# A second attention that loops over halves of the query heads, with the first half's scaling, splitting and output projection inside the loop and three banks for turning

## The chip, the cores and the metric

One Trainium2 chip with 8 cores. Each core runs the same program on one of eight batch rows; nothing passes between the cores. The metric is the device time of the slowest core in microseconds. A core has five engines with an instruction queue each: PE (TensorE, matrix products), ACT (ScalarE), DVE (VectorE), POOL (GpSimd) and SP (SyncE, which issues most transfers). Each works through its queue in order, and waits on semaphores that the others raise. In the profile PEld is TensorE's loading of weights.

## The reference

For each batch row, x has 112 rows of 512 columns and ctx has 375 rows of 512. Four steps follow one another:

```python
x = x + cross_attention(layer_norm(x), ctx)        # 16 heads of 128, one more key and value from a bias
x = x + cross_attention(layer_norm(x), ctx)        # other weights
x = x + gelu(layer_norm(x) @ w_fc1 + b) @ w_fc2 + b
# the second model's attention: 32 query heads of 16 that share 8 key heads
q = (x @ Wq + bq).reshape(b, l, 8, 4, 16)
k = (ctx @ Wk + bk).reshape(b, s, 8, 16);  v = (ctx @ Wv + bv).reshape(b, s, 8, 16)
attn = softmax(q . k / sqrt(16) + mask)
x = layer_norm((attn @ v).reshape(b, l, 512) @ Wo + bo + x)
```

## The kernel before

Products are taken in three passes: each operand is split into an upper part and a residual of a type that TensorE reads fast, and upper x upper, upper x residual and residual x upper are added up. ScalarE makes the upper parts, VectorE or POOL the residuals.

The attentions of the first model and its feed-forward part take the first 285 us or so and are not touched by the change. After them stands the second model's attention, the "second attention" here.

Its queries: the 512 columns are projected as two halves of 256 (`queries1`, L1111), VectorE adds the bias row (L1621), TensorE turns the result (`queries1_turn`, L1126), ScalarE and VectorE split it (L742, L1625). The columns lie so that j (0 to 3, the query head within a group) is the outer index: half 0 holds j = 0, 1, half 1 holds j = 2, 3. `pick_pair` (L1139) spreads one pair of key heads c (0 to 3) over 128 rows with two products, and `picked_out` (L745, L1628) copies it out. There are six picks: for c = 0 and 1 by halves of j, for c = 2 and 3 whole.

The loop: eight units k, one for each key head, with four items each (the four j). For an item TensorE takes the scores (`scores1`, L1157, three banks in rotation), VectorE adds the mask and takes the row maximum (`masked`, L1632; the trace shows a custom operation and a read of its accumulator), ScalarE takes the exponential and its row sum (`exps1`, L749). Of a unit, three tiles of 448 columns are turned (`probs1_turn`, L1180, four transposes each) into one of four banks (`t1_ps`, L251) and copied out (`probs1_out`) by ScalarE (tile 0 of every unit, tile 2 of units 3 and 7) or VectorE (the others). A turn waits until the tile four before it is copied out. In the queues, scores and masked passes run two units ahead of the turns. 16 tile buffers hold turned probabilities; two of them are `hT` and `wide`.

`heads1_out` (L1195) multiplies turned probabilities by the values into one bank, for 448 columns, 32 output rows for each of four key heads side by side. Half 0 of it (units 0 to 3) stands in the loop at units 4 and 5, half 1 behind the loop.

Behind the loop: VectorE inverts the row sums and widens them (L1667, L1669), TensorE turns them (L1242), ScalarE copies them (L781), `heads1_out(1, t)`, VectorE scales (L1681), ScalarE and VectorE split (L785, L1686), TensorE projects the output in 24 products of 256 columns, half of the columns after the other (L1259), VectorE adds each half to x (L1694) and takes its statistics (L1696), and normalises (L1699 to L1708, with a power on POOL, L381). SyncE sends the two halves out (L353).

Of the kernel before, what the change touches and what calls it, by code (L numbers as in the profile page):

```python
# [9 lines left out]
ACT = mybir.ActivationFunctionType  # L10
# [21 lines left out]
ORDER = [2 * p + a for a in range(2) for p in range(PAIRS)]  # L32
# [47 lines left out]
PT_TILES = 16  # L80
PT_EARLY = 14
RAW_FREE = 4 * D
assert BLOCK["LO", 0] % RAW == 0
WHOLE = 2
PICKED = [(0, 0), (1, 0), (0, 1), (1, 1), (2, WHOLE), (3, WHOLE)]
QH_ACT = [(0, 0), (1, 1), (3, WHOLE)]
QH_DVE = [(1, 0), (0, 1), (2, WHOLE)]
PICK_COLS = [slice(0, 2), slice(2, 4), slice(0, 4)]

PT_ACT = [(k, t) for k in range(KV) for t in range(NT) if t == 0 or t == 2 and k % 4 == 3]  # L90
PT_DVE = [(k, t) for k in range(KV) for t in range(NT) if (k, t) not in PT_ACT]


def pt_tile(k, t):

    n = NT * k + t
    return n if n < PT_TILES else (n - PT_TILES) % J * NT + (n - PT_TILES) // J


def pt_free(k, t):  # L100

    return max(0, (NT * k + t - PT_TILES) // J + 1)

# [57 lines left out]
def build(nc, x_d, first_d, mask_d, w_d, wv_d, par_d, pick_d, rows_d, qrow_d, vrow_d, gb_d, out_d):  # L161
    st = ExitStack()
    with st:
# [74 lines left out]
        for i, home in ((2, hT), (5, wide)):  # L238
            pT1.insert(i, home[:, :, :].rearrange("p j q -> p (j q)"))
        pT1 += [raw_flat[:, i * J * S:(i + 1) * J * S] for i in range(PT_TILES - PT_EARLY)]  # L240
# [6 lines left out]
        q1_out = (proj[NUMBER["Q1", 0, 0] % 3], proj[(NUMBER["Q1", 0, 0] + 1) % 3])  # L247
        y1_ps = (y_ps, s_ps[1])
        v1_ps = (s_ps[1][:, 0:P], o_ps[:, 0:P], o_ps[:, P:2 * P])
        s1_ps = (s_ps[0], s_ps[1], y_ps)  # L250
        t1_ps = (proj[0], proj[1], proj[2], t_ps)  # L251
# [21 lines left out]
         hb_lo, wv_lo, g_hi, g_lo, max1_done, pt1_dve, z1_inv, z_wide, o_norm, fin, k1_lo, qh_dve, half_stats) = (  # L273
            sem(n) for n in ("w_lo", "ctx_lo", "proj_out", "max_done", "z_inv", "p_norm", "pt_lo", "o_add", "o_lo",                              "q_lo", "y_add", "ln_step", "hn_out", "ht_dve", "hb_lo", "wv_lo", "g_hi", "g_lo", "max1_done",
                             "pt1_dve", "z1_inv", "z_wide", "o_norm", "fin",
                             "k1_lo", "qh_dve", "half_stats"))

        consts, pool_step, kbias, k_col, root, bo_add, pads, w_lo_pool, last_hi = (
            sem(n) for n in ("consts", "pool_step", "kbias", "k_col", "root", "bo_add", "pads", "w_lo_pool", "last_hi"))
# [11 lines left out]
        def pick_out_ps(c, part):  # L291
            n, cols = PICKED.index((c, part)) % TB, PICK_COLS[part]
            return t1_ps[n][:, 0:(cols.stop - cols.start) * S].rearrange("p (j q) -> p j q", q=S)
# [17 lines left out]
        def _(sp):  # L311
# [38 lines left out]
            for half in range(2):  # L350
                cols = slice(half * D // 2, (half + 1) * D // 2)
                sp.wait_ge(fin, half + 2)
                sp.dma_start(out_d[:, cols], x_sb[:, cols]).then_inc(out_stored, 16)  # L353
# [4 lines left out]
        def _(pool):  # L358
# [111 lines left out]
        def _(act):  # L470
# [269 lines left out]
            for half in range(2):  # L740
# [4 lines left out]
            def picked_out(c, part):  # L745
                act.wait_ge(pick_mm, PICKED.index((c, part)) + 1)
                act.activation(qh_all[:, c, PICK_COLS[part]], pick_out_ps(c, part), ACT.Copy).then_inc(qh_act, 1)

            def exps1(k, js):  # L749
                for j in js:  # L750
                    act.wait_ge(max1_done, J * k + j + 1)
                    i = k % PS * J + j
                    act.activation(p_sb[:, i, 0:T], p_sb[:, i, 0:T], ACT.Exp, bias=nmax1[:, i:i + 1], scale=-1.0,
                                   accum_out=zsum1[:, j, ORDER[k]:ORDER[k] + 1]).then_inc(exp1, 1)

# [1030 lines left out]
```

## Time and profile before

| | |
|---|---|
| time of the runs shown | 337.3 us, the median of 3 (335.91 to 339.89) |
| the profiled execution's own time | 335.39 us |
| its span on the slowest core (core 7) | 332.7 us |
| spans of the cores | 329.9 to 332.7 us |
| mean granted clock of TensorE | 0.989 to 0.998 of full speed |
| busy over the span: PE, DVE, ACT, POOL | 92%, 74%, 63%, 41% |

The span runs from the first to the last instruction on a core; the time holds some 2.7 us more. All rows below are of core 7, with times from the start of its span. Shares over the whole span say little about the stretch that the change touches, which is the last 45 us.

### The profile page before, as it was taken

The numbers are of one execution on the slowest core, as the hardware profiler recorded it, in microseconds if no ns is written. First come the engines' busy times: TensorE is split into PE (matmuls) and PEld (weight loads), VectorE is DVE, ScalarE is ACT, GpSimd is POOL, SyncE is SP. The second block draws the span as 40 slices with busy tenths as digits, with TensorE's granted clock in tenths as the row PEclk, the third lists the DMA queues.
The fourth block names the chain that finished last, engine by engine and source line by source line (L and its number), as shares of the span: only waits on it lengthen the run. The fifth ranks groups of instructions, "written<-read, shape, count | busy, mean of one in ns | idle before, by whom it ended". The sixth has DMA issues, their size and how long they took to land.

```text
span 331.8 us, 5265 instructions; the slowest of 8 cores (329.9 to 332.7 us)
## 1 busy us (share of the span) xinstructions
PE 305.1 (92%) x1784; PEld 263.7 (79%) x1784; DVE 246.0 (74%) x523; ACT 209.9 (63%) x487; POOL 137.5 (41%) x148
## 2 busy tenths in 40 slices
PE   2998799999999999999999999999998988988972
PEld 2965798899899889878988988998787777966541
DVE  1475878868577858879678686688888898389944
ACT  3375667767547756636767676477658658379940
POOL 0238837364086052206514630760617900960001
PEclk9999999999999999999999999999999999999998
DMA  7996484463434553333554634435453299200000
GB/s 188 304 280 187 163 276 138 154 248 126 154 130 141 217 178 126 128 127 122 162 195 107 234 127 156 144 151 219 150 193 102 92 314 324 50 0 0 2 0 29
DMA packets 9129, 50.92 MB, mean 153 GB/s; under 512 B 1256, under 2 KB 1720, under 8 KB 3616
## 3 DMA queue, kind: packets, MB, share of 16 engines
q1 hardware_dynamic: 8848, 50.57, 46.0%
q8 instruction: 14, 0.23, 0.3%
q14 instruction: 11, 0.09, 0.1%
q0 software_dynamic: 256, 0.03, 0.1%
HBM read 50.33 MB, written 0.23 MB: 152 GB/s over the span
## 4 chain that ended last, share of the span: by engine, by line
PE 59%; issue 11%; DVE 9%; DMA 9%; POOL 6%; ACT 4%; SPq 1%; POOLq 0%; DVEq 0%; ACTq 0%
PE bank L799 49%; DMA w_raw<-in_w 9%; DVE w_split L1268 5%; PE bank L878 4%; POOL w_split L404 4%; PE bank L860 3%; PE bank L880 2%; POOL w_split L465 1%; ACT w_split L479 1%; DVE p_all L1296 1%; PE bank L840 1%; DVE v_s L1268 1%; POOL w_split L461 1%; ACT v_s L492 1%; DVE rstd L1356 0%
## 5 line engine op out<-in xcount | busy, mean ns | idle before, releaser
L404 POOL TENSOR_TENSOR w_split<-w_raw,w_split 128x512 fp32r<-128x512 f32 x72 | 95.7, 1358 | 56.6 <-ACT w_split L479 53.5
L479 ACT ACTIVATE w_split<-w_raw 128x512 fp32r<-128x512 f32 x164 | 90.7, 627 | 11.2 <-DMA w_raw<-in_w 10.5
L799 PE MATMUL bank<-ctx_s,w_split 128*128 128x376 f32 x384 | 74.6, 339 | 2.1 <-DVE w_split L1268 2.1
L799 PE MATMUL bank<-w_split,ctx_s 128*128 128x512 f32 (+1 forms) x288 | 71.5, 397 | 0.7 <-DVE w_split L1268 0.6
L1268 DVE TENSOR_TENSOR w_split<-w_raw,w_split 128x512 fp32r<-128x512 f32 x92 | 66.3, 764 | 2.7 <-ACT w_split L479 2.7
L799 PEld LDWEIGHTS bank<-ctx_s,w_split 128*128 128x128 f32 x384 | 65.2, 188 | 3.7 <-DVE w_split L1268 3.0
L799 PEld LDWEIGHTS bank<-w_split,ctx_s 128*128 128x128 f32 (+1 forms) x288 | 52.6, 186 | 13.0 <-DVE w_split L1268 1.4
L799 PE MATMUL bank<-w_split,hb_s 128*112 128x512 f32 x144 | 36.4, 399 | 0.8 <-DVE hb_s L1268 0.4
L395 POOL DMA_DIRECT2D v_s<-vbias_s x8 | 4.6, 569 | 72.8 <-DVE v_s L1268 72.8
L799 PEld LDWEIGHTS bank<-w_split,hb_s 128*112 128x112 f32 x144 | 24.2, 175 | 8.2 <-POOL w_split L404 0.8
L500 ACT ACTIVATE p_all<-bank,nmax 112x376 f32<-112x376 f32 x32 | 18.2, 572 | 19.3 <-DVE nmax L1289 19.3
L507 ACT ACTIVATE pT_s<-bank 128x336 fp32r<-128x336 f32 x32 | 14.4, 450 | 21.5 <-PE bank L860 20.3
L1289 DVE TENSOR_REDUCE nmax<-bank 112x1 f32<-112x376 f32 x32 | 16.8, 542 | 12.2 <-PE bank L799 12.2
L485 ACT ACTIVATE kT_s<-bank,par 128x375 fp32r<-128x375 f32 x32 | 18.0, 572 | 10.6 <-PE bank L799 10.0
L878 PE MATMUL bank<-pT_s,v_s 128*128 128x224 f32 (+1 forms) x96 | 23.8, 321 | 0.5 <-DVE v_s L1268 0.5
L799 PE MATMUL bank<-w_split,oT_s 128*112 128x512 f32 x96 | 23.7, 395 | 0.0
L1268 DVE TENSOR_TENSOR pT_s<-bank,pT_s 128x336 fp32r<-128x336 f32 x32 | 16.1, 503 | 10.1 <-ACT pT_s L507 10.1
L1296 DVE TENSOR_SCALAR p_all<-p_all,rz 112x376 f32<-112x376 f32 x32 | 22.4, 700 | 1.1
L1268 DVE TENSOR_TENSOR v_s<-bank,v_s 128x512 fp32r<-128x512 f32 (+1 forms) x24 | 16.5, 688 | 7.5 <-ACT v_s L492 7.4
L799 PE MATMUL bank<-kT_s,qT_s 128*112 128x376 f32 x96 | 20.4, 337 | 1.3 <-DVE qT_s L1324 1.3
L880 PE MATMUL bank<-pT_s,v_s 128*128 128x112 f32 (+1 forms) x96 | 21.3, 222 | 0.0
L381 POOL TENSOR_TENSOR rstd<-rstd 112x1 f32<-112x1 f32 x4 | 3.1, 770 | 43.6 <-DVE rstd L1701 30.8
(139 smaller groups left out, 490.9 us busy)
## 6 DMA issues: line engine op xcount, KB each, us to landing
w_raw<-in_w SPq DMA_DIRECT2D x42, 1024.0 KB, 6.0
q_row<-in_qrow SPq DMA_DIRECT2D x9, 224.0 KB, 7.4
bo<-in_rows SPq DMA_DIRECT2D x1, 896.0 KB, 22.9
p_all<-in_first SPq DMA_DIRECT2D x2, 443.5 KB, 5.2
p_all<-in_first SPq DMA_DIRECT2D x1, 887.0 KB, 9.3
bo<-in_gb SPq DMA_DIRECT2D x1, 448.0 KB, 8.3
p_all<-in_pick SPq DMA_DIRECT2D x1, 264.0 KB, 8.0
p_all<-in_wv SPq DMA_DIRECT2D x1, 256.0 KB, 7.3
```

Of the source, the lines that this page charges most:

```text
L404: pool.tensor_tensor(lo, full, f32(hi), ALU.subtract).then_inc(w_lo_pool, 1)
L479: act.activation(hi, full, ACT.Copy).then_inc(w_hi, 1)
L485: act.activation(kT_s[:, n % KT, 0, 1:T1], keys_out(w, h)[:, 1:T1], ACT.Identity, bias=par[:, P_BK + n:P_BK + n + 1]).then_inc(k_hi, 1)
L500: act.activation(p_sb[:, n % PR, 0:T1], s_ps[n % 2][0:S, 0:T1], ACT.Exp, bias=nmax[:, n % PR:n % PR + 1], accum_out=zsum[:, n % PR:n % PR ...
L507: act.activation(pT_s[:, n % 2, 0, :], t_ps[:, 0:NT * S], ACT.Copy).then_inc(pt_hi, 1)
L799: mm = pe.matmul(out, l(a), r(b), start=(i == 0 and k == 0), stop=(i == len(pairs) - 1 and k == len(PASSES) - 1))
L860: mm = pe.transpose(t_ps[:, t * S:(t + 1) * S], p_sb[:, n % PR, t * P:(t + 1) * P], ident[0:S, 0:S])
L878: pe.matmul(out[:, first:first + 2 * S].rearrange("p (l q) -> p l q", l=2), v_parts[0], pT_s[0:r, n % 2, :, t * S:(t + 1) * S], start=(t = ...
L880: mm = pe.matmul(out[:, first:first + S], v_parts[1], pT_s[0:r, n % 2, 0, t * S:(t + 1) * S], start=False, stop=(t == NT - 1))
L1268: dve.tensor_tensor(out_lo, full, f32(out_hi), ALU.subtract).then_inc(s_lo, 1)
L1289: dve.tensor_reduce(nmax[:, n % PR:n % PR + 1], s_ps[n % 2][0:S, 0:T1], AX.X, ALU.max, negate=True).then_inc(max_done, 1)
L1296: dve.tensor_scalar(p_sb[:, n % PR, 0:T1], p_sb[:, n % PR, 0:T1], rz[:, n % PR:n % PR + 1], None, ALU.mult).then_inc(p_norm, 1)
```

## The change

The loop's units are cut another way. A unit is now (jp, a, cp): a half jp of the query heads (j = 0, 1 or j = 2, 3), a, and two of the four pairs c. Its four items are two pairs c with two j each. There are again eight units of four items and three tiles; units 0 to 3 are the first half of the query heads, 4 to 7 the second.

So the picks become eight, all of two j (224 columns). The first half's sums are inverted in unit 3 (VectorE), widened by POOL, turned in unit 4 (TensorE) and copied in unit 5 (ScalarE); its heads product comes in quarters of 224 columns at units 2 and 4; it is scaled, split (unit 5) and projected (`out1_first`, unit 6, into the bank `t_ps`, which no longer serves for turning). `heads1_out(1, 0)` stands at unit 6 too. What stays behind the loop is the second half: its sums, `heads1_out(1, 1)`, scaling and splitting by one j at a time, twelve products of 256 columns (`out1_last`), and an addition of the first half's product to x.

Turning has three banks, one for each tile of a unit; a turn waits for the same tile of the unit before. Twelve tile buffers instead of 16. The projection of the queries, turns, splits and picks ahead of the loop are woven in another order. The second half of the output is sent from ScalarE's queue.

```diff
-ORDER = [2 * p + a for a in range(2) for p in range(PAIRS)]
+UNITS = [(jp, a, cp) for jp in range(2) for a in range(2) for cp in range(2)]
+HEADS1 = (slice(0, 2), slice(2, 3), slice(3, 4))
+PICKED = [(c, jp) for jp in range(2) for c in range(PAIRS)]
+z1_ps = (t_ps, s_ps[0])
-t1_ps = (proj[0], proj[1], proj[2], t_ps)
+pick_ps = (proj[(NUMBER["Q1", 0, 0] + 2) % 3], t_ps) + q1_out
...
 POOL
+            for jp in range(2):
+                js = slice(2 * jp, 2 * jp + 2)
+                pool.wait_ge(z1_inv, jp + 1)
+                pool.tensor_copy(rz_wide[:, js, :, :], zsum1[:, js, :].unsqueeze(3).broadcast_to([S, 2, KV, HS])).then_inc(z_wide, 1)
...
 ACT
+            queries1_hi(0)
             picked_out(0, 0)
-            picked_out(1, 1)
-            exps1(0, range(J))
-            picked_out(3, WHOLE)
-            exps1(1, range(J))
+            queries1_hi(1)
+            exps1(0, range(0, 1))
+            picked_out(2, 0)
+            exps1(0, range(1, 3))
+            picked_out(0, 1)
+            exps1(0, range(3, 4))
+            exps1(1, range(0, 2))
+            picked_out(2, 1)
+            exps1(1, range(2, 4))
...
+            for u in range(len(UNITS)):
+                if u == 5:
+                    sums1_out(0)
+                probs1_out(u, 0)
+                if u + 2 <= LAST:
+                    exps1(u + 2, range(0, 3))
+                if u == 5:
+                    heads1_hi(0)
+                probs1_out(u, 1)
+                if u + 2 <= LAST:
+                    exps1(u + 2, range(3, J))
+                probs1_out(u, 2)
+            sums1_out(1)
+            heads1_hi(1)
+            heads1_hi(2)
+            act.wait_ge(fin, 3)
+            act.dma_start(out_d[:, D // 2:D], x_sb[:, D // 2:D]).then_inc(out_stored, 16)
...
 PE
             queries1(0)
-            queries1(1)
+            queries1(1, range(0, 2))
             queries1_turn(0)
-            values1(2, range(0, 2))
-            queries1_turn(1)
+            queries1(1, range(2, 4))
+            values1(2, range(0, 1))
             pick_pair(0, 0)
             pick_pair(1, 0)
-            values1(2, range(2, 4))
-            pick_pair(0, 1)
+            queries1_turn(1)
+            pick_pair(2, 0)
             scores1(0, 0)
             scores1(0, 1)
+            pick_pair(3, 0)
+            values1(2, range(1, 4))
+            scores1(0, 2)
+            pick_pair(0, 1)
             pick_pair(1, 1)
-            scores1(0, 2)
             scores1(0, 3)
...
+                if k == 2:
+                    pe.wait_ge(q_lo, GROUPS + 2)
...
+                if u:
+                    wait_probs(pe, u - 1, t)
...
+            for u in range(len(UNITS)):
+                for n in range(J):
+                    if u + 2 <= LAST:
+                        scores1(u + 2, n)
+                    if n < NT:
+                        probs1_turn(u, n)
+                if u in (2, 4, 6):
+                    heads1_out(*divmod(u // 2 - 1, 2))
+                if u == 4:
+                    sums1_turn(0)
+                if u == 6:
+                    out1_first()
+            sums1_turn(1)
+            heads1_out(1, 1)
+            out1_last()
...
 DVE
+            queries1_out(0)
+            queries1_lo(0)
             picked_out(1, 0)
-            picked_out(0, 1)
-            masked(0, range(J))
-            picked_out(2, WHOLE)
-            masked(1, range(J))
+            queries1_out(1)
+            masked(0, range(0, 2))
+            queries1_lo(1)
+            picked_out(3, 0)
+            masked(0, range(2, 3))
+            picked_out(1, 1)
+            masked(0, range(3, 4))
+            masked(1, range(0, 1))
+            picked_out(3, 1)
+            masked(1, range(1, 4))
             values1_out(1)
             values1_out(2)
...
+            for u in range(len(UNITS)):
+                if u == LAST:
+                    sums1_inverse(1)
+                if u + 2 <= LAST:
+                    masked(u + 2, range(0, 2))
+                if u == 5:
+                    heads1_norm(0)
+                probs1_out(u, 0)
+                probs1_out(u, 1)
+                if u + 2 <= LAST:
+                    masked(u + 2, range(2, J))
+                if u == 3:
+                    sums1_inverse(0)
+                if u == 5:
+                    heads1_lo(0)
+                probs1_out(u, 2)
+            dve.wait_ge(y_mm, GROUPS + 1)
+            dve.wait_ge(bo_add, 4)
+            dve.wait_ge(y_add, GROUPS + 2)
+            dve.tensor_tensor(x_sb[:, :], x_sb[:, :], t_ps[0:S, :], ALU.add).then_inc(y_add, 1)
+            heads1_norm(1)
+            heads1_norm(2)
+            heads1_lo(1)
+            heads1_lo(2)
```

## Rows read from the trace of the kernel before

**Rows 1.** Groups by form, 286 to 333: engine, operation, shapes, count | busy, mean ns | idle before.

```profile
L753 ACT ACTIVATE p_all<-p_all,nmax 112x375 f32<-112x375 f32 x32 | 19.1, 607 | 0.0
```

**Rows 2.** Timeline of ACT: start, duration, line, operation, count, idle before and its releaser.

```profile
299.30 0.53 ACT L762 ACTIVATE w_raw<-bank 128x448 f32<-128x448 f32 x1
299.73 0.60 ACT L753 ACTIVATE p_all<-p_all,nmax 112x375 f32<-112x375 f32 x1
...
302.10 0.53 ACT L762 ACTIVATE w_raw<-bank 128x448 f32<-128x448 f32 x1
...
316.48 0.54 ACT L762 ACTIVATE w_raw<-bank 128x448 f32<-128x448 f32 x1
```

**Rows 3.** Timeline of DVE, one unit of the loop.

```profile
298.35 0.53 DVE L1642 CUSTOM_DVE_ANT_0 p_all<-bank,mask_sb 112x375 f32<-112x375 f32 x1
...
301.29 0.54 DVE L1642 CUSTOM_DVE_ANT_0 p_all<-bank,mask_sb 112x375 f32<-112x375 f32 x1
```

**Rows 4.** Timelines of DVE, ACT, PE and SP behind the loop.

```profile
321.69 0.69 DVE L1681 TENSOR_TENSOR wide<-bank,hT 128x224 f32<-128x224 f32 x2 [2.66 <-PE bank L1203]
...
322.11 0.85 ACT L785 ACTIVATE oT_s<-wide,par 128x224 fp32r<-128x224 f32 x2 [2.38 <-DVE wide L1681]
...
323.13 3.09 PE L1259 MATMUL bank<-w_split,oT_s 128*112 128x256 f32 x24 [1.58 <-DVE oT_s L1686]
...
324.85 0.42 DVE L1694 TENSOR_TENSOR x_sb<-x_sb,bank 112x256 f32<-112x256 f32 x1 [1.40 <-PE bank L1259]
325.31 0.43 DVE L1696 BATCH_NORM_STATS2 stats_halves<-x_sb 112x6 f32<-112x256 f32 x1
326.26 0.42 DVE L1694 TENSOR_TENSOR x_sb<-x_sb,bank 112x256 f32<-112x256 f32 x1 [0.53 <-PE bank L1259]
...
329.89 0.81 SPq L353 DMA_DIRECT2D out<-x_sb  x2
```

**Rows 5.** Timelines of DVE, PE and ACT ahead of the loop.

```profile
289.22 0.42 DVE L1621 TENSOR_TENSOR q_sb<-bank,q_row 112x256 f32<-112x256 f32 x1 [1.37 <-PE bank L1122]
...
290.37 0.36 PE L1129 MATMUL bank<-ident,q_sb 112*128 112x112 f32 x2
...
291.15 0.39 DVE L1625 SCALAR_TENSOR_TENSOR qT_s<-bank,qT_s 128x224 fp32r<-128x224 f32 x1 [0.16 <-ACT qT_s L742]
...
291.64 0.68 PE L1153 MATMUL bank<-qT_s,pick 128*128 128x224 f32 x4
...
292.13 0.36 ACT L747 ACTIVATE v_s<-bank 128x224 fp32r<-128x224 f32 x1 [0.21 <-PE bank L1153]
...
293.01 0.52 PE L1170 MATMUL bank<-kT_s,v_s 128*112 128x376 f32 x2
...
293.54 0.55 DVE L1642 CUSTOM_DVE_ANT_0 p_all<-bank,mask_sb 112x375 f32<-112x375 f32 x1
...
294.13 0.61 ACT L753 ACTIVATE p_all<-p_all,nmax 112x375 f32<-112x375 f32 x1
```

**Rows 6.** Timeline of PE in the heads product, one of four side by side.

```profile
319.49 0.54 PE L1203 MATMUL bank<-ctx_raw,v_wide 128*32 128x448 f32 x1
...
319.86 0.54 PE L1203 MATMUL bank<-ctx_raw,v_wide 128*32 128x448 f32 x1
```

**Rows 7.** Timelines of PE and of its weight loads: turns in the loop.

```profile
300.69 0.55 PE L1191 MATMUL bank<-ident,p_all 112*128 112x112 f32 x4
301.00 0.41 PE L1170 MATMUL bank<-kT_s,v_s 128*112 128x376 f32 x1
...
315.60 2.31 PEld L1191 LDWEIGHTS bank<-ident,p_all 112*128 112x128 f32 x24 [0.73 <-ACT p_all L753]
```

**Rows 8.** Groups by form, 286 to 333: a POOL operation.

```profile
L465 POOL TENSOR_TENSOR w_split<-w_raw,w_split 128x512 fp32r<-128x512 f32 x4 | 5.0, 1317 | 0.0
```

**Rows 9.** Timeline of PE after a pause.

```profile
281.38 4.61 PE L1018 MATMUL bank<-w_split,v_s 128*112 128x256 f32 x24 [1.98 <-DVE v_s L1268]
```

**Rows 10.** Stretch by engine: busy PE, PEld, DVE, ACT, POOL; granted clock, DMA share, GB/s.

```profile
282.00:283.00 1.00, 1.00 (x7) 1.00 (x6) 0.00 (x0) 1.00 (x3) 0.62 (x1) 0.50 0.75 156
```

More of the change, by code:

```diff
@@ L349, in _ @@
             sp.dma_start(gb, gb_d.partition_broadcast(S)).then_inc(gb_loaded, 16)
[L350 to L353, printed above, removed]
+            sp.wait_ge(fin, 2)
+            sp.dma_start(out_d[:, 0:D // 2], x_sb[:, 0:D // 2]).then_inc(out_stored, 16)
             sp.wait_ge(out_stored, 32)
@@ L739, in _, with queries1_hi @@
                                ACT.Copy).then_inc(hb_hi, 1)
-            for half in range(2):
+            def queries1_hi(half):
                 act.wait_ge(qt_mm, GROUPS + half + 1)
@@ L1109, in turn_x, with queries1 @@
                 mm.then_inc(ht_mm, 1)
-            def queries1(half):
+            def queries1(half, part=range(C)):
                 cols = slice(half * D // 2, (half + 1) * D // 2)
-                for c in range(C):
+                for c in part:
                     if half == 0:
@@ new lines, in sums1_turn, with out1_first @@
+            def sums1_turn(jp):
+                pe.wait_ge(z_wide, jp + 1)
+                if jp == 0:
+                    picked(*PICKED[-1])
+                else:
+                    pe.wait_ge(max1_done, J * len(UNITS))
+                for j in range(2 * jp, 2 * jp + 2):
+                    mm = pe.transpose(z1_ps[jp][:, j % 2 * S:(j % 2 + 1) * S], q_sb[:, j * P:(j + 1) * P], ident[0:S, 0:S])
+                mm.then_inc(z_mm, 1)
+            def out1_first():
+                for h in range(2):
+                    for l, r in PASSES:
+                        if h + l + r == 0:
+                            pe.wait_ge(o_hi, 2 * GROUPS + 1)
+                            pe.wait_ge(o_lo, 2 * GROUPS + 1)
+                        if r:
+                            wait_low(pe, ("LO", 0), h)
+                        mm = pe.matmul(t_ps[0:S, :], oT_s[:, l, h, :], weights(("LO", 0), r)[:, h, :],
+                                       start=(h + l + r == 0), stop=(h == 1 and l == 1))
+                mm.then_inc(y_mm, 1)
@@ new lines, in out1_last @@
+            def out1_last():
+                passes = [(0, r, half, h) for h in (2, 3) for half in range(2) for r in range(2)] + [
+                    (1, 0, half, h) for half in range(2) for h in (2, 3)]
+                for l, r, half, h in passes:
+                    if half + r == 0:
+                        if l == 0 or h == 2:
+                            pe.wait_ge(o_lo if l else o_hi, 2 * GROUPS + h)
+                        else:
+                            pe.wait_ge(o_lo, 2 * GROUPS + 3)
+                    if r:
+                        wait_low(pe, ("LO", 0), h)
+                    cols = slice(half * D // 2, (half + 1) * D // 2)
+                    mm = pe.matmul(y1_ps[half][0:S, 0:D // 2], oT_s[:, l, h, :], weights(("LO", 0), r)[:, h, cols],
+                                   start=(l + r == 0 and h == 2), stop=(l == 1 and h == 3))
+                    if l == 1 and h == 3:
+                        mm.then_inc(y_mm, 1)
@@ L1240, in _ @@
[L1240 to L1261 removed]
+            pick_pair(2, 1)
@@ L1617, in _, with queries1_out @@
             dve.wait_ge(q_row_loaded, 16 * (GROUPS + 1))
-            for half in range(2):
+            def queries1_out(half):
                 cols = slice(half * D // 2, (half + 1) * D // 2)
```

306 lines of the change are left out of this document (126 added, 180 removed).

## The prediction

> **What bounds the kernel now.** I read the page first: the chain that ended last runs through TensorE projections until about 290 us, and the diff leaves all of that alone, so only the last 45 us count. Next the groups of instructions from 286 us on. The reader should see there that the 32 exponentials of ScalarE (L753) have no idle time at all before them [rows 1]. Then the timeline of ScalarE: from the first exponential at 294.13 [rows 5] to the copy that follows the last one at 316.48 [rows 2] it never stops: 32 exponentials of 0.593 (a unit of four and one copy takes 2.80; a copy takes 0.43) [rows 2] and eight copies of 448 columns make 22.4 us. I call 316.48 the point E. VectorE is nearly as full: a unit of four masked passes and two copies takes 2.94 [rows 3], more than ScalarE's 2.80, and VectorE survives only because every fourth unit hands one copy to ScalarE. Anything put on either of the two inside this loop therefore lengthens it. TensorE has slack there. Last, the timelines behind E: what follows is a serial chain, normalising at 321.69, splitting at 322.11, 24 matmuls from 323.13, the two additions at 324.85 and 326.26, and 6.44 us from the second addition to the end of the span at 332.7 [rows 4]. From E to the end it is 16.2 us. That is what the change wants to shorten, and the loop pays for it.
>
> **The change part by part, before the loop.** The first turn of the queries no longer stands behind all of the second half's matmuls. VectorE adds the first half at 289.22 for 0.42, so the turn starts near 289.7 instead of 290.37; from the turn to the residual split is 0.78 and from there to the first pick 0.49 [rows 5]: picks at 291.0 instead of 291.64. But VectorE's order is now the copy of pick (1,0), then the second half's addition. The second pick starts 0.26 after the first, its copy 0.49 later (as ScalarE's 292.13 stands to 291.64 [rows 5]), at 291.7; 0.35 on the addition starts, at 292.1, and the second turn follows it at 292.55. TensorE idles for a microsecond, and a turn and a pick later the first score starts at 292.95, against 293.01. With 0.53 to the masked pass and 0.59 more to the exponential [rows 5] the first exponential comes at 294.05: nothing gained.
>
> Then it loses. The third score writes the bank in which the second turn lay, so it waits for the second residual split, which VectorE runs only behind two masked passes: split at 294.4, score 294.9, masked pass 295.4, exponential 296.0, where ScalarE is free at 295.5. Cost 0.5. The copy of pick (3,1) holds the sixth masked pass: 0.2. On ScalarE three copies of 224 columns stand between exponentials where one of 448 stood: each 0.26 by the 0.36 of its row less the 0.10 by which a copy runs into the next instruction [rows 2, 5], 0.36 at most, so 0.78 for 0.43: 0.35. Together with the small gain ScalarE reaches its first copy at 300.25 instead of 299.30 [rows 2]: **+0.95**. VectorE enters the loop at 299.55 instead of 298.35 [rows 3], so its lead shrinks from 0.95 to 0.70.
>
> **Inside the loop.** Three banks instead of four: a turn waits for the copy of the same tile of the unit before. Where VectorE copied it, that is long enough ago. The lead falls 0.14 a unit; ScalarE's third exponential starts waiting when it is under 0.44, in unit 2, and unit 3 adds a reciprocal on VectorE (0.25): **+0.15**. In unit 4 the third turn waits for a copy that ScalarE makes at the end of its unit 3, near 312.1; behind it on TensorE stand the last score of that unit, a quarter of the heads product and the turn of the sums. A quarter is six passes of half the 448 columns; a pass of 448 takes 0.37 (319.49 to 319.86) [rows 6]: 1.13 if columns set it. If feeding 24 pairs of weights and matmul sets it, at the 0.077 of a pair of turns (four in the 0.31 from 300.69 to the score at 301.00, [rows 7]), 1.85. I take 1.2, since a pass of four still starts together in the trace. The Trainium skill ("TensorE: Matmul & The Clock Gate", Measured speedup vs the span model) says that tiles packed side by side last one matmul and a few ns a tile; by that rule a quarter costs the lower end and the sum would be +1.5, by the turns' row +3.7; no run here shows the 224-column form yet. So the scores of unit 7 start at 314.05 and their masked passes at 314.6, 0.6 after VectorE was free.
>
> In unit 5 ScalarE first copies the sums, **+0.26**. VectorE's normalising, which needs those sums, comes at 315.5; a tile's copy follows, and VectorE reaches the third masked pass at 316.36; its exponential starts at 316.95, where ScalarE was ready at 316.72: **+0.23**. The upper split of the first heads adds **+0.37** (two take 0.85 in [rows 4], the first runs into the second). With 0.04 of rounding the point E moves by 0.95 + 0.15 + 0.26 + 0.23 + 0.37 + 0.04 = 2.0, to 318.5. The widening copy on the pool engine costs nothing here: 1.32 for a larger operation at most [rows 8], and TensorE needs it a unit later, or behind the projection at the end.
>
> **Behind E.** VectorE's residual split of the first heads waits for the upper one, until 318.05, and the third copy of unit 5 is queued behind it: 318.42 to 319.05. With three banks the third turn of unit 6 waits for just that copy: 319.1. In TensorE's order now stand a quarter of the heads product (1.2) and the first half of the output projection (1.4, half of the 24 matmuls at 323.13 [rows 4]) ahead of the turns of unit 7, although unit 7's exponentials are done at 318.5. From E: turn 0.6, quarter 0.95 to 2.15, projection to 3.55, three turns of 0.4 (24 weight loads in 2.31, [rows 7]), copy of the last 0.6 after its start (0.55 long, [rows 7]) at 4.95, last third of the last quarter at 5.5, normalising at 6.35, split at 6.65, first of 12 matmuls at 7.1, first addition 8.55. The second addition now waits for VectorE (addition and statistics, 0.46 and 0.43 [rows 4]) and not for TensorE, 9.5; 6.44 more gives 15.9, against 16.2: **-0.3**. The second output transfer on ScalarE's queue gains nothing: SyncE's two issues last 0.81 [rows 4], and the first is out when the second half is ready. The whole addition of the first half's product lies under the wait for the last quarter.
>
> Sum: 2.0 - 0.3 = **+1.7 us** on the profiled execution's 335.4 (span 332.7 and 2.7 around it), 337.1. The median of the three runs shown, 337.3, lies 1.9 above that execution; the forecast for the median is 337.3 + 1.7 = **339.0 us**. Bounds: turns of 0.31 instead of 0.4 and quarters of 1.13 make +1.2; copies of 0.36 add 0.4, making +2.1; quarters of 1.85, three on the path, make +3.7.
>
> **Rivals.**
> 1. The clock falls. Before the third turn of unit 6 TensorE has nothing to do from about 316.9 to 319.1. In the trace a pause of 1.98 us was followed by a granted clock of 0.50 (1.2 GHz in place of 2.4) [rows 10], and 24 matmuls took 4.61 [rows 9] against 3.09 for the same shape at full clock, after a pause of 1.58 [rows 4]. Price 1.5, so +3.2, 340.5. For it: the pause is longer than the one after which it fell. Against it: one row, and it need not hit the slowest core. The Trainium skill ("TensorE: Matmul & The Clock Gate", What you observe and What's actually happening) calls the slow clock the default that activity lifts; the trace agrees in that the fall follows a pause.
> 2. The quarters are bound by feeding, 1.85 each: +3.7, 341.0. For it: the turns' pitch; against it: the concurrent start in [rows 6].
> 3. Faster: TensorE gets the third turn of unit 6 early. Place: the third copy of unit 5 on VectorE. Each microsecond that it lands earlier moves the quarter and the projection under ScalarE's last exponentials; it decides from 1.7 us earlier (about 317.3 instead of 319.05), and at most 3.4 is to be had (then unit 7's turns start at E): 2.0 - 0.3 - 3.4 = -1.7, 335.6. For it: two waits of VectorE stand ahead of that copy, 0.6 for the masked pass and 0.75 for the upper split; against it: they add up to 1.35 only.
> 4. It does nothing: the prologue's 0.95 is not there (VectorE's waits overlap otherwise) and the tail gains as said: +0.7, 338.0.
>
> **How the numbers follow.** Forecast 0.50, clock 0.20, quarters 0.08, faster 0.10, nothing 0.12. One per cent (3.4 us) is about what a measurement of this kernel can tell from no change; that is below 333.9 and above 340.7. Faster by that needs more than rival 3 can give: 0.03. Slower: two fifths of rival 1 and most of rival 2 with the tip of the forecast, 0.17. The rest, 0.80, lies within. The range leaves out half of rivals 2 and 3 and some of the runs' own scatter: 335.8 to 341.6; the forecast's own is 338.2 to 340.
>
> **What would show it.** The first copy of unit 0 on ScalarE near 300.2 and the last exponential ending near 318.5; VectorE idle twice in unit 5; TensorE idle for 2 us ahead of the third turn of unit 6, and then a quarter, six matmuls of 512 columns and only then unit 7's turns; normalising some 6.3 us after the last exponential, and 3.2 instead of 4.6 us from there to the second addition. I would be wrong if unit 7's turns ran right behind its exponentials, if the first copy of unit 0 came at 299.3, or if the granted clock fell in the tail.

## The result, and the profile after

In 20 runs of each kernel the median went from 336.26 to 338.16 us. The ratio is 1.0064, with an interval of 1.0041 to 1.0088: slower by 1.4 to 3.0 us. That is clear of no change, though single runs of the two kernels overlap, and it is less than one per cent. The forecast was 339.0, slower by 1.7. Two of the 20 runs before took 365.4 and 366.5 us, in a slower state of the chip, and the ratio leaves them out.

The cores of one execution do not start the second attention together (they are 2.8 us apart in the trace before and 1.2 us in the one after), so positions are counted here from the query's first addition on VectorE (289.22 in the rows of before [rows 5], 289.74 on the profiled core 4 of after). The eight cores agree within 0.15 us, except where two values stand.

| from the query's first addition, us | before | after |
|---|---|---|
| first exponential | 4.90 | 4.94 |
| first copy of turned probabilities on ScalarE | 10.06 | 10.89 |
| last exponential starts | 26.64 | 28.88 |
| normalising behind the loop starts | 32.44 | 36.27 on cores 2 and 7, 37.7 to 37.8 on the six others |
| second addition to x starts | 37.01 | 39.3, and 40.7 to 40.8 |
| end of the core's span | 43.48 | 45.6 to 45.7, and 47.0 to 47.3 |

The timeline of ScalarE after, with the rows that answer to [rows 2] and [rows 5] (start, duration, line, operation; in brackets the idle time before and what ended it):

```profile
294.67 0.61 ACT L758 ACTIVATE p_all<-p_all,nmax 112x375 f32<-112x375 f32 x1 [0.78 <-DVE nmax L1690]
...
295.28 0.34 ACT L752 ACTIVATE v_s<-bank 128x224 fp32r<-128x224 f32 x1
295.52 0.60 ACT L758 ACTIVATE p_all<-p_all,nmax 112x375 f32<-112x375 f32 x1
...
296.58 0.61 ACT L758 ACTIVATE p_all<-p_all,nmax 112x375 f32<-112x375 f32 x1 [0.38 <-DVE nmax L1690]
...
300.62 0.53 ACT L765 ACTIVATE w_raw<-bank 128x448 f32<-128x448 f32 x1
...
315.21 0.34 ACT L769 ACTIVATE hT<-bank 128x224 f32<-128x224 f32 x1
315.56 0.54 ACT L765 ACTIVATE w_raw<-bank 128x448 f32<-128x448 f32 x1
...
316.59 0.60 ACT L758 ACTIVATE p_all<-p_all,nmax 112x375 f32<-112x375 f32 x1
...
317.64 0.61 ACT L758 ACTIVATE p_all<-p_all,nmax 112x375 f32<-112x375 f32 x1 [0.36 <-DVE nmax L1690]
...
318.25 0.47 ACT L776 ACTIVATE oT_s<-wide,par 128x224 fp32r<-128x224 f32 x1
318.62 0.59 ACT L758 ACTIVATE p_all<-p_all,nmax 112x375 f32<-112x375 f32 x1
...
319.21 0.52 ACT L765 ACTIVATE w_raw<-bank 128x448 f32<-128x448 f32 x1
```

ScalarE, which before never waited between its exponentials, now waits twice for a row maximum by more than 0.3 us, once ahead of the loop and once in unit 7, and has the sums' copy (315.21) and the upper split (318.25) between its exponentials. The last copy shown is the point E: 29.47 us after the query's first addition, where it was 27.26 before.

VectorE after, beside [rows 3] and [rows 4]:

```profile
315.28 0.55 DVE L1690 CUSTOM_DVE_ANT_0 p_all<-bank,mask_sb 112x375 f32<-112x375 f32 x1 [0.81 <-PE bank L1194]
...
318.75 0.45 DVE L1717 SCALAR_TENSOR_TENSOR oT_s<-wide,par,oT_s 128x224 fp32r<-128x224 f32 x1 [0.67 <-ACT oT_s L776]
319.12 1.15 DVE L1697 COPY w_raw<-bank 128x448 f32<-128x448 f32 x2
...
327.52 0.46 DVE L1711 TENSOR_TENSOR wide<-bank,hT 128x112 f32<-128x112 f32 x2 [0.73 <-PE bank L1223]
...
330.54 0.41 DVE L1767 TENSOR_TENSOR x_sb<-x_sb,bank 112x256 f32<-112x256 f32 x1
```

And TensorE after, beside [rows 6, 7]:

```profile
312.57 0.60 PE L1206 MATMUL bank<-ident,p_all 112*128 112x112 f32 x4 [0.77 <-ACT ctx_raw L765]
...
313.49 0.36 PE L1223 MATMUL bank<-w_raw,v_wide 128*32 128x224 f32 x2
...
313.68 0.36 PE L1223 MATMUL bank<-w_raw,v_wide 128*32 128x224 f32 x2
...
314.73 0.41 PE L1194 MATMUL bank<-kT_s,v_s 128*112 128x376 f32 x1
...
319.79 1.01 PE L1206 MATMUL bank<-ident,p_all 112*128 112x112 f32 x4 [1.99 <-DVE w_raw L1697]
320.72 2.47 PE L1223 MATMUL bank<-w_raw,v_wide 128*32 128x224 f32 x24
323.12 1.65 PE L1248 MATMUL bank<-w_split,oT_s 128*112 128x512 f32 x6
324.61 1.31 PE L1206 MATMUL bank<-ident,p_all 112*128 112x112 f32 x12
...
328.27 1.66 PE L1265 MATMUL bank<-w_split,oT_s 128*112 128x256 f32 x12 [0.89 <-ACT oT_s L776]
```

Read from the bottom up: unit 7's twelve turns start at 324.61, 5.4 us after the end of its last exponential, because the third turn of unit 6, a quarter and the first half's projection stand ahead of them, and that third turn waits 1.99 us for the third copy of unit 5, queued on VectorE behind the residual split (318.75). The four turns after the pause last 1.01 instead of 0.60, and from the start of the quarter to the projection it is 2.40 (320.72 to 323.12), where the run with the filled pause below has 1.28: the clock. By stretches of a microsecond on this core (columns as in [rows 10]), it is the granted clock that says so:

```profile
318.00:319.00 1.00, 0.00 (x0) 0.00 (x0) 0.33 (x3) 1.00 (x4) 0.00 (x0) 1.00 0.00 0
319.00:320.00 1.00, 0.21 (x1) 0.22 (x2) 1.00 (x3) 0.73 (x3) 0.00 (x0) 0.82 0.00 0
320.00:321.00 1.00, 1.00 (x8) 0.65 (x11) 0.43 (x2) 0.00 (x0) 0.00 (x0) 0.50 0.00 0
...
323.00:324.00 1.00, 1.00 (x8) 0.71 (x5) 0.00 (x0) 0.00 (x0) 0.00 (x0) 0.97 0.00 0
```

After the same pause of 1.99 us the clock of core 2 stays at 2.4 GHz. TensorE starts 20 and 18 products in two of its stretches, where core 4 starts 8 in the one at half clock:

```profile
319.00:320.00 1.00, 1.00 (x20) 0.67 (x22) 0.84 (x3) 0.00 (x0) 0.00 (x0) 1.00 0.00 0
320.00:321.00 1.00, 1.00 (x18) 0.53 (x7) 0.15 (x1) 0.00 (x0) 0.40 (x1) 1.00 0.00 0
```

### The profile page after: what moved, and what is told of

It reads as the page before. It is cut to its first block, busy times and chain, and to the rows that moved or that the text cites. A ratio compares the mean times of both kernels' runs of the same rounds, so it can differ in the third digit from the quotient of the medians.

```text
span 337.1 us, 5379 instructions; the slowest of 8 cores (334.4 to 337.1 us)
## 1 busy us (share of the span) xinstructions
PE 307.2 (91%) x1830; PEld 265.7 (79%) x1830; DVE 246.2 (73%) x527; ACT 210.6 (62%) x490; POOL 137.9 (41%) x150
## 4 chain that ended last, share of the span: by engine, by line
PE 66%; DVE 14%; DMA 7%; issue 5%; ACT 4%; POOL 2%; SPq 1%; POOLq 0%; DVEq 0%; ACTq 0%
PE bank L822 52%; DMA w_raw<-in_w 7%; DVE w_split L1316 4%; PE bank L901 4%; DVE p_all L1690 3%; PE bank L883 3%; POOL w_split L405 2%; PE bank L903 2%; PE bank L1041 1%; DVE w_raw L1697 1%; DVE p_all L1344 1%; ACT w_split L484 1%; DVE v_s L1316 1%; PE bank L863 1%; PE bank L1145 1%
## 5 line engine op out<-in xcount | busy, mean ns | idle before, releaser
L822 PEld LDWEIGHTS bank<-w_split,oT_s 128*112 128x112 f32 x96 | 16.6, 174 | 5.1 <-issue 0.4
```

Source lines behind the costliest of these rows:

```text
L822: mm = pe.matmul(out, l(a), r(b), start=(i == 0 and k == 0), stop=(i == len(pairs) - 1 and k == len(PASSES) - 1))
```

## The experiments

Each ratio is to the kernel before on the same chip; positions are in us from the query's first addition, as above. Where a fence is shown, the time of that addition on its core is given, so that its rows can be turned into positions.

**Is the lower clock the 1.5 us?** To the kernel after, nine products of a score's shape, whose results are thrown away, are added in the pause; they go into the bank `t_ps`, which they may write once ScalarE has copied the sums out of it.

```diff
+                    if (u, n) == (6, 2):
+                        pe.wait_ge(z_out, 1)
+                        for i in range(9):
+                            pe.matmul(t_ps[0:S, 0:T1], qh_all[:, 0, 0, :], kh_all[:, 0, 0, :], start=True, stop=True)
                     if n < NT:
                         probs1_turn(u, n)
```

> The changed kernel with nine products of 376 columns, whose result is thrown away, in TensorE's pause ahead of the third turn of unit 6 (1.99 us). Theory: the pause lets the granted clock fall on most cores, and the fall costs 1.5 us there; then with the pause cut to about 0.5 us no core falls in the tail, the stretch from the first query addition to the end is 45.6 to 45.7 us on all eight cores, and the ratio falls by up to 0.0045, to about 1.002. Rival: the clock falls for another reason, or the fall does not reach the slowest core; then six cores of eight still fall, or the ratio stays at 1.006.

Ratio 1.003 [1.0009, 1.0051]. All eight cores end at 45.6 to 45.8. ScalarE's copy E and TensorE's timeline in the tail (first addition at 288.98):

```profile
318.48 0.52 ACT L765 ACTIVATE w_raw<-bank 128x448 f32<-128x448 f32 x1
...
316.84 1.78 PE L1302 MATMUL bank<-kT_s,v_s 128*112 128x376 f32 x9
319.06 0.60 PE L1206 MATMUL bank<-ident,p_all 112*128 112x112 f32 x4 [0.43 <-DVE w_raw L1701]
319.59 1.34 PE L1223 MATMUL bank<-w_raw,v_wide 128*32 128x224 f32 x24
320.87 1.65 PE L1248 MATMUL bank<-w_split,oT_s 128*112 128x512 f32 x6
322.35 1.31 PE L1206 MATMUL bank<-ident,p_all 112*128 112x112 f32 x12
```

The third turn still waits for the same copy; only the pause is filled, the clock holds, and the normalising behind the loop comes at 36.3 on every core. The fall is shown to be the 1.5 us between the two groups of cores. The positions show it; the intervals of the two ratios, 1.0064 and 1.003, overlap. Without the fall the kernel is still the slower one.

**The order around the splits.** The upper split of the first heads goes behind the last exponential, the residual split behind the second copy of unit 6, so that the third copy of unit 5 no longer waits for either.

```diff
                     exps1(u + 2, range(0, 3))
-                if u == 5:
-                    heads1_hi(0)
                 probs1_out(u, 1)
                 if u + 2 <= LAST:
                     exps1(u + 2, range(3, J))
+                if u == 5:
+                    heads1_hi(0)
                 probs1_out(u, 2)
...
-                if u == 5:
+                if u == 6:
                     heads1_lo(0)
```

> The changed kernel with one order changed: ScalarE's upper split of the first heads stands behind the last exponential, VectorE's residual split behind the second copy of unit 6, so that the third copy of unit 5 no longer waits for them. Theory: that copy sets the third turn of unit 6 and everything behind it; then the turn comes 1.1 us earlier, TensorE's pause shrinks from 2.0 to 0.9 us, the clock does not fall, and the ratio falls to 0.998 to 1.003. Rival: what is late next (the residual split before the projection) takes the gain back; then the projection starts as late as now and the ratio stays within 0.002 of 1.006.

Ratio 0.9992 [0.9972, 1.0012]. The last exponential starts at 28.50 (0.38 earlier, the split's own time on ScalarE), and the pause is less than half. VectorE's third copy of unit 5 (the first of the two in its row) and TensorE's turn (first addition at 288.51):

```profile
316.76 1.15 DVE L1697 COPY w_raw<-bank 128x448 f32<-128x448 f32 x2
...
317.43 0.60 PE L1206 MATMUL bank<-ident,p_all 112*128 112x112 f32 x4 [0.86 <-DVE w_raw L1697]
```

The clock falls on no core; normalising at 35.15, end at 44.4 to 44.7. Counted from the query's first addition that third turn comes 1.13 earlier (28.92 for 30.05), and the normalising 1.12 earlier than on those cores of after whose clock held. The copy that the turn waits for is 1.13 earlier too (28.25 for 29.38). Of that, 0.37 is the residual split's own time on VectorE (318.75 to 319.12 in the rows after), and the other 0.76 is what it waited there for ScalarE's upper split (0.67 of it shown as idle). ScalarE's own 0.38 is not a part of it: the last exponential comes earlier by it, but E does not move (29.47), since the split now stands ahead of that copy.

**The order ahead of the loop.** VectorE takes the second addition of the queries ahead of the copy of pick (1,0), and the second residual split ahead of the first two masked passes.

```diff
-            picked_out(1, 0)
             queries1_out(1)
-            masked(0, range(0, 2))
+            picked_out(1, 0)
             queries1_lo(1)
+            masked(0, range(0, 2))
```

> The changed kernel with VectorE's order ahead of the loop changed: the second half's query addition stands before the copy of pick (1,0), the second residual split before the first two masked passes. Theory: these two orders cost the prologue its 0.8 us and more; then the first exponential comes 1.0 us earlier, at 3.9 us after the first query addition instead of 4.9, the first copy of unit 0 at 9.6 to 10.0 instead of 10.9, and the ratio falls by 0.003, to 1.003. Rival: the loop is set by VectorE, which enters it no earlier; then the last exponential stays at 28.9 us and the ratio at 1.006.

Ratio 1.0007 [0.9979, 1.0036], not told from 1. First exponential at 4.05, first copy at 9.51 (before 10.06, after 10.89), last exponential at 27.35. From the first exponential to the first copy it is 5.46, with no wait, against 5.95 after and 5.16 before: the order takes the wait out, and the 0.30 that stays is the three small copies. The picks by halves could have been an earlier start; in the order of the change they were a later one. The pause of 1.99 is still there on all eight cores, and the clock's fall on seven.

**Both together.**

> The two orders of e3_lo_late and e4_qout together in the changed kernel. Theory: they act at different places (ahead of the loop, and in unit 5) and add up: the exponential that starts last comes at 27.0 us after the first query addition (28.9 in the changed kernel, 28.5 and 27.35 with one order each), the second output addition at 36.7 (40.8, 38.2, 37.8 to 39.3), the end at 43.0 against 43.5 before the change, the ratio at 0.993 to 0.997. Rival: TensorE's queue in the loop takes back what the exponentials gain, since the projection still stands ahead of the turns of unit 7; then the end stays at 44 us and the ratio at 0.999.

Ratio 0.9961 [0.9941, 0.9982]; last exponential at 26.98, normalising at 33.6, end at 42.9 to 43.0. The two add up: 1.12 and 1.53 of the normalising with one order each, 2.65 together.

**The projection out of the way.** On top of both, the first half's projection stands behind the last heads product, and the addition of its result behind VectorE's splits.

```diff
-                if u == 6:
-                    out1_first()
             sums1_turn(1)
             heads1_out(1, 1)
+            out1_first()
             out1_last()
...
+            heads1_norm(1)
+            heads1_norm(2)
+            heads1_lo(1)
+            heads1_lo(2)
             dve.wait_ge(y_mm, GROUPS + 1)
...
-            heads1_norm(1)
-            heads1_norm(2)
-            heads1_lo(1)
-            heads1_lo(2)
```

> As e5_lo_qout, and the first half's output projection moved on TensorE from ahead of the turns of unit 7 to behind the last quarter of the heads product, with the addition of its product to x behind the last residual split. Theory: ahead of the turns it delays everything behind it by its 1.4 us, behind the last quarter it lies under scaling and splitting; then normalising starts some 2 us earlier than in e5_lo_qout, the end comes 1.4 to 2.0 us earlier, and the ratio is 0.988 to 0.993. Rival: the copies of unit 7 set the end, and the projection hid under them; then the end is that of e5_lo_qout or later by the part of the projection that scaling doesn't hide, 0.3 us.

Ratio 0.9937 [0.9912, 0.9963]. Normalising comes at 32.18, 1.44 earlier, which is the projection's own 1.5; from there to the second addition it is 3.47 instead of 3.02, since the projection is not wholly covered by scaling and splitting. Together the end is 1.0 earlier, short of the 1.4 to 2.0 expected. In the changed kernel, then, the projection was not under ScalarE's last exponentials: it was in front of the turns.

**Three banks alone.** The kernel before, with three turning banks, one for each tile of a unit.

```diff
-                if n >= TB:
-                    turned_out((n - TB) // NT, (n - TB) % NT)
+                if k:
+                    turned_out(k - 1, t)
                 else:
...
-                    mm = pe.transpose(t1_ps[n % TB][:, j * S:(j + 1) * S], p_sb[:, k % PS * J + j, t * P:(t + 1) * P],
+                    mm = pe.transpose(proj[t][:, j * S:(j + 1) * S], p_sb[:, k % PS * J + j, t * P:(t + 1) * P],
...
```

> The kernel before with one part of the change alone: turned probabilities go through three banks, one for each tile of a unit, in place of four in rotation. Theory: in the loop TensorE has slack for it; it costs what the turns of unit 7 wait for the copies of unit 6 behind the loop, 0.3 to 0.5 us, ratio 1.001. Rival: a turn that waits for ScalarE's copy in unit 4 holds back the scores and with them VectorE and ScalarE; then the exponential that starts last comes later than 26.65 us after the first query addition by 0.5 us or more, and the ratio is 1.003 or above.

Ratio 1.0045 [1.0024, 1.0066]: the first copy is where it was, the last exponential 0.75 later (27.38), the end 1.05 later (44.5). That is the rival's case. Its timelines of TensorE, VectorE and ScalarE (first addition at 290.35):

```profile
312.19 0.60 PE L1191 MATMUL bank<-ident,p_all 112*128 112x112 f32 x4 [0.86 <-ACT ctx_raw L762]
...
316.55 0.55 DVE L1642 CUSTOM_DVE_ANT_0 p_all<-bank,mask_sb 112x375 f32<-112x375 f32 x1 [0.63 <-PE bank L1170]
...
317.14 0.61 ACT L753 ACTIVATE p_all<-p_all,nmax 112x375 f32<-112x375 f32 x1 [0.59 <-DVE nmax L1642]
```

Unit 4's third turn waits for the copy that ScalarE makes at the end of its unit 3; the scores behind it are late, VectorE waits for them, ScalarE for VectorE.

**The same with the copy early.** To tell whether it is the number of banks or the place of that copy, ScalarE copies tile 2 of units 3 and 7 behind the second exponential of its unit.

```diff
                 if k + 2 < KV:
-                    exps1(k + 2, range(0, 3))
-                probs1_out(k, 1)
-                if k + 2 < KV:
-                    exps1(k + 2, range(3, J))
+                    exps1(k + 2, range(0, 2))
                 probs1_out(k, 2)
+                if k + 2 < KV:
+                    exps1(k + 2, range(2, J))
```

> The kernel before with three turning banks, and ScalarE's copy of tile 2 of units 3 and 7 stands behind the second exponential of its unit, not behind the fourth. Theory: what three banks cost in the loop is that the third turn of unit 4 waits for that copy (0.83 us of TensorE's idle time there with the copy at the end of the unit, in the run with three banks alone). With the copy early the last exponential goes from 27.38 us behind the query's first addition back to 26.65 to 26.8, and the ratio from 1.0045 to 1.001 to 1.002 (some 0.3 us behind the loop remain). Rival: another wait sets it (the masked products' banks, or VectorE's own unit of 2.94 us); the last exponential stays at 27.3 to 27.4, ratio 1.0045.

All positions are those of the kernel before on every core: last exponential 26.63 to 26.70, normalising 32.44, end 43.4 to 43.6. No ratio is on record for this run; the reading rests on the positions. ScalarE's copy and TensorE's turn in it (first addition at 289.87):

```profile
309.92 0.54 ACT L762 ACTIVATE ctx_raw<-bank 128x448 f32<-128x448 f32 x1
...
310.69 0.55 PE L1190 MATMUL bank<-ident,p_all 112*128 112x112 f32 x4
```

The turn follows without a wait. With the copy early the fourth bank is worth nothing; with three banks the place of this one copy cost the whole 1.05 us, the tail's 0.3 too, which was not expected. The early copy with four banks was not run.

**The early copy in the changed kernel.**

> The changed kernel with one thing altered: ScalarE's copy of tile 2 of units 3 and 7 stands behind the second exponential of its unit. Theory: of the 1.41 us by which the stretch from the first copy to the last exponential grew in the changed kernel, 0.6 to 0.75 is unit 4's third turn waiting for that copy (0.75 in the run of the kernel before with three banks alone, 0.66 between the two best versions); the last exponential goes from 28.88 to 28.15 to 28.3 us behind the query's first addition, and the pause ahead of unit 6's third turn stays, with the lower clock on most cores, so the ratio goes to about 1.004. Rival: the wait for the masked passes of units 5 and 7 stays whatever unit 4 does, since the sums' copy and the upper split hold ScalarE anyway; the last exponential stays within 0.2 of 28.88.

ScalarE's second, third and last exponentials of unit 7 follow one another with nothing between but the upper split (first addition at 287.63):

```profile
314.21 0.60 ACT L758 ACTIVATE p_all<-p_all,nmax 112x375 f32<-112x375 f32 x1
...
314.81 0.60 ACT L758 ACTIVATE p_all<-p_all,nmax 112x375 f32<-112x375 f32 x1
...
315.77 0.60 ACT L758 ACTIVATE p_all<-p_all,nmax 112x375 f32<-112x375 f32 x1
```

The last exponential starts at 28.13, 0.75 earlier; the pause ahead of unit 6's third turn is 2.04 us and the clock falls on four cores (end 46.4 to 46.6 on two of them, 47.8 on the two where it comes back last; 44.8 to 45.0 on the four others). Ratio 1.0057 [1.0026, 1.0088], which is not told from the 1.0064 of the changed kernel: in the traced execution the two cores that end last, at 47.8, are later than any of the changed kernel (47.3), so on these two the clock took more than the 0.75 that the loop gave.

**The output's queue.** The kernel after with both output halves on SyncE's queue, and the kernel before with the second half on ScalarE's.

```diff
             sp.dma_start(out_d[:, 0:D // 2], x_sb[:, 0:D // 2]).then_inc(out_stored, 16)
+            sp.wait_ge(fin, 3)
+            sp.dma_start(out_d[:, D // 2:D], x_sb[:, D // 2:D]).then_inc(out_stored, 16)
...
-            act.wait_ge(fin, 3)
-            act.dma_start(out_d[:, D // 2:D], x_sb[:, D // 2:D]).then_inc(out_stored, 16)
```

> The changed kernel with one part undone: both halves of the output go out on SyncE's queue again. The prediction counted this part at nothing; then the ratio to the kernel before stays at the change's 1.006 and the time outside the span stays at 1.8 us. Rival: the 2.7 us that lay around the span before became 1.8 us because the second transfer moved to ScalarE's queue; then the time outside the span goes back to about 2.7 us and the ratio rises by about 0.003, to 1.009.

> The kernel before with one part of the change alone: the second half of the output goes out on ScalarE's queue. By e1_sp_out, where undoing it added 0.2 us outside the span, the time outside the span falls by 0.2 us and the ratio is 0.999 to 1.000, which these rounds tell from 1 barely if at all. Rival: in this kernel the whole difference in the time outside the span (a median of 2.4 us before against 1.8 after) hangs on it; then the ratio is 0.998.

Ratios 1.0068 [1.0042, 1.0095] and 0.998 [0.9958, 1.0001]; neither tells the queue's part from nothing. The time beside the longest span (each run's time less its longest core) is 1.83 us in the median of after's runs, 2.0 with both halves on SyncE, 2.4 (2.0 to 3.5) for the kernel before and 2.4 for it with ScalarE's queue. Inside the span, from the second addition to the end, it is 6.38 in the mean of after's cores and 6.45 with both halves on SyncE, 6.47 for the kernel before and 6.37 for it with ScalarE's queue. The queue is worth 0.1 us inside the span in both kernels, and 0.2 beside it in the changed kernel; beside the kernel before nothing of it is seen. Why the kernel before has 0.4 more beside its span than the changed one with the same queue stays open.

**All of it.** Late splits, the order ahead of the loop, the projection behind the heads product, and ScalarE's copy of tile 2 behind its second exponential.

> The version with the late splits, the query's part ahead of the loop reordered and the first half of the output projection behind unit 7's turns, plus the early copy of tile 2 of every unit on ScalarE. Theory: the loop gets shorter by what unit 4's third turn waited; the last exponential goes from 26.98 us to 26.4 to 26.7, the end from 41.9 to 41.4 to 41.7, ratio 0.992. Rival: VectorE's unit of 2.94 us sets the loop there; last exponential 26.9 to 27.0, ratio 0.9937.

Ratio 0.9929 [0.9898, 0.9961]; last exponential at 26.32, normalising at 31.5, end at 41.3 to 41.4 on all cores, 2.1 before the kernel before and 4.3 to 6 before the changed one. TensorE's timeline (first addition at 289.12):

```profile
315.83 0.60 PE L1205 MATMUL bank<-ident,p_all 112*128 112x112 f32 x4 [0.86 <-DVE w_raw L1695]
316.36 1.35 PE L1222 MATMUL bank<-w_raw,v_wide 128*32 128x224 f32 x24
317.64 1.37 PE L1205 MATMUL bank<-ident,p_all 112*128 112x112 f32 x12
...
320.41 1.66 PE L1247 MATMUL bank<-w_split,oT_s 128*112 128x512 f32 x6
321.90 1.57 PE L1264 MATMUL bank<-w_split,oT_s 128*112 128x256 f32 x12
```

The turns come behind the quarter, and the projection runs while the heads are scaled and split. By its positions it is the fastest kernel of this study: against the version without the early copy (0.9937) the loop is 0.66 shorter, which the times alone could not tell.

## Why the forecast held

The forecast was slower by 1.7 us, within one per cent. It came out at 1.9 us between the medians and 2.15 by the ratio, and the mechanism was right up to E. From E on, the agreement is partly luck. The granted clock fell in the tail, which the prediction had named as a sign of being wrong: its main line put the fall at nothing, and its rival 1 carried it. The gain of 0.3 behind E was not there either, and the time beside the span fell by 0.6, for which the prediction had no term. A core whose clock held ends 2.2 later than before and one whose clock fell 3.7; less 0.6 that is 1.6 or 3.1, and the measured change lies between. The absolute 339.0 is 0.8 above the measured 338.16, since it starts from the 337.3 of three runs where 20 runs gave 336.26. Its steps, in its own order:

| step | forecast | measured |
|---|---|---|
| first exponential | 0.08 earlier | 0.04 later |
| prologue, first copy of unit 0 | +0.95 | +0.83 |
| lead running out in units 2 and 3 | +0.15 | +0.18 |
| sums' copy in unit 5 | +0.26 | +0.35 |
| third exponential of unit 7 waits | +0.23 | +0.46 |
| upper split | +0.37 | +0.37 |
| point E | +2.0 | +2.21 |
| from E to the end, at full clock | -0.3 | 0.0 |
| clock in the tail | 0 (rival 1: +1.5) | +1.5 on six of eight cores in the traced execution |
| time beside the span | 0 | -0.6 |

**The prologue** was right: the wait for the second residual split is 0.47 (296.58 less 295.52 is 1.06, where an exponential's pitch is 0.59), three small copies cost 0.29 more than one large one. The 0.2 for the copy of pick (3,1) was not there. That the wait hung on VectorE's order, as the working said, the run with the other order shows: there the wait is gone, the 0.30 of the copies is not, and the first exponential comes 0.9 earlier as well.

**The loop** went by the mechanism named: unit 4's third turn starts at 312.57 on a core whose query is 0.52 later, so at 312.05 in the forecast's count (312.1), the masked passes of unit 7 at 314.76 (314.6), VectorE idle for 0.81 (0.6). Mis-sized was the step "its exponential starts at 316.95, where ScalarE was ready at 316.72: +0.23"; from one exponential to the next it is 1.05 (316.59 to 317.64) instead of 0.59. What the working did not see is that one copy's place made nearly all of ScalarE's waits in the loop: with it early, 0.13 of the lead's 0.18, 0.11 of the sums' copy and the 0.46 go, 0.70 of the 0.75 measured.

**The quarter** takes 1.28 at full clock from its start to the projection (319.59 to 320.87 in the run with the filled pause), and its six passes are 0.19 apart (313.49 and 313.68 in the loop of core 4), half of the 0.37 of a pass of 448 columns [rows 6]. So the columns set it, and rival 2, with 1.85, falls.

**Behind E**, the steps to "projection to 3.55" were a little short: without the clock's fall the turns of unit 7 start 3.87 after E (322.35 less 318.48 in the run with filled pause; the turn ahead of the quarter takes 0.53 instead of 0.35, quarter and projection 0.08 more each), the normalising 6.8 after it (forecast 6.35), and the end 16.2, as before [rows 2, 4]. The shorter way from normalising to the second addition is there, 3.02 instead of 4.57. It is spent ahead of the normalising: by the split ahead of the third copy of unit 5, which the run with the late splits gets back (1.1), and by the projection ahead of the turns, which the run with the projection behind the heads product gets back (1.4, of which 0.4 is lost again behind it).

**Rival 1** did happen, on six of eight cores of the traced execution, at its forecast price, and in each of the four traced executions in which the clock fell here the core with the longest span is one of those. The time was still not 340.5. Of the 2.3 us between, 1.0 is the starting value of three runs, and 0.6 is the time beside the span. For the rest a reason can be argued but not shown, since the other executions have no trace: not every core falls, and the cores reach the second attention 1.2 us (after) to 5.4 us apart (the run with both orders), so the latest core need not be one that lost 1.5. The longest span of the kernel after is 336.3 in the median of its runs; that of the kernel before is known from the rounds of the first experiments, 333.2. That is +3.1, and less 0.6 it is 2.5, within the interval of 1.4 to 3.0. **Rival 3** had the right lever: without the split ahead of the third copy of unit 5 the turn and the normalising both came 1.1 earlier, one for one as it said, and the clock held; the 1.7 that it needed were not to be had there. **Rival 4** (no cost in the prologue) falls. The output on ScalarE's queue, put at nothing, is worth 0.1 us inside the span and 0.2 beside it in the changed kernel.

## What to carry to other kernels

Work that is moved into a loop to shorten the tail has to stand behind the chain that ends the loop in every queue, not only have its inputs early: here a split ahead of a copy cost 1.1 us and a projection ahead of twelve turns 1.0 net, and between them they took back the 1.55 us by which the tail got shorter. Before a bank is added, look at which copy its next writer waits for and whether that copy can be made earlier in the same queue; moving one made three banks as good as four here. And a pause of TensorE costs twice where the clock falls after it, so price it with both.

## What the runs showed of the hardware

A pause of TensorE of 1.98 to 2.04 us, on all eight cores, was followed by a granted clock of 0.50 on six cores in the kernel after, on three with both output halves on SyncE (the same work up to there), on seven with the other order ahead of the loop and on four with the early copy. No core's clock fell after the pause of 1.58 ahead of the output projection of the kernel before [rows 4], and none after one of 0.86 to 0.87 (the runs with the late splits). Nine discarded products in the pause kept 1.00 everywhere. One execution of each kernel was traced; since two with the same work have six and three, which cores fall is not set by the work alone. The price of a fall was 1.4 to 1.5 us on the six cores of the kernel after, and 1.5 or 2.85 in the run with the early copy.
